# Gated delta-rule layer on one Trainium2 core: block-inverse shares between residual and state, and an order of their own for the fill steps

## The chip, the cores and the metric

The kernel runs on one core of one Trainium2 chip. The metric is device time in microseconds. Engines: PE is TensorE (matmuls; PEld its weight loads), DVE VectorE, ACT ScalarE, POOL GpSimd, SP the engine that issues the DMAs. Each engine executes its own list of instructions in order and waits on semaphores for the others.

## What is computed

One layer: a layer norm, then a gated delta-rule attention (4 batches x 16 heads, 512 tokens, key and value width 128), multiplied by the silu of a mixture of experts, and added to the input. Cut to what matters here:

```python
mixed = silu(causal_conv4(xn @ W_qkv))            # q, k, v per head
q, k = l2norm(q) * 128 ** -0.5, l2norm(k)
for t in tokens:                                   # per batch and head
    S = S * exp(g_t)
    delta = (v_t - k_t @ S) * beta_t
    S = S + outer(k_t, delta)
    o_t = q_t @ S
o = rmsnorm(o * silu(xn @ W_z)) * norm_weight
x = x + (o @ W_out) * silu(moe(xn))
```

## The kernel before

`front` does the layer norm, the gates and the mixture of experts; the change leaves it alone. `mixer` does the attention, head by head: 64 heads (4 batches x 16), a pipeline of `LAST` = 83 steps. In step t head `a1 = t-1` is projected and convolved, head `a2 = t-2` is transposed, normed and masked, head `up = t-15` has its block inverse doubled in size on TensorE, head `hc = t-16` runs the recurrence, and heads `yq`, `yh` (one and two steps later) are normed and multiplied by `W_out`. So steps 0 to 15 only fill the pipeline, steps 16 to 64 have all parts, and the last ones drain it.

The recurrence goes over four chunks of 128 tokens. Per chunk a chain crosses four engines: `state_in` (PE, L874) reads the state with the keys; `residual` (DVE, L1191) makes the right-hand side; `solve` (PE, L887) multiplies by the inverted triangular matrix; `delta` (ACT, L1082) copies it out; `outputs` (PE, L898 and L902) makes the state's update and the chunk's output; `state` (DVE, L1201 for the first chunk, L1205 for the next two) updates the state, from which `state_in` of the next chunk reads. After chunk 3 `gated` (L1214) multiplies the output by the gate, and `norm` (L1220) starts its norm.

Beside that chain DVE has, per step: `conv` (L1163), three taps for each of key, query and value, the zeroth tap coming from ACT (`tap0`, L1013); `factors` (L1171 to L1175), four small instructions on the key norms, whose last one releases GpSimd's work on the head (`be`: L1341, L1343, the key scaling L1332 and then the weight split L1350); and `masked` (L1181), which scales the Gram matrices that PE makes (`grams`, L798), two chunks at a time. PE's `project` (L771) has two banks in turn: the value projection waits for the key's taps, the next key projection for the query's.

The triangular 32x32 diagonal blocks of eight heads (a group) are inverted together on DVE, column by column: `invert` takes two instructions a column, a multiply (L1249) and a subtract (L1251), both with two SBUF inputs. The 31 columns of a group are cut into 16 shares by the table `COLUMNS`; share k holds the columns from `COLUMNS[k]` to before `COLUMNS[k+1]`. `eliminate(c)` is called four times a step and picks the share from 4t + c - 41, so that share 0 comes at c = 1 of step 10, 18, 26 and so on, share 15 at c = 0 four steps later, and four of eight steps are free of shares, but for the last share at the head of a fifth. c = 1 is called the second slot here, c = 2 the third, c = 3 the fourth; in the kernel before they stand behind masks 0 and 1, behind masks 2 and 3, and at the step's end; c = 0 stands ahead of the first state. Share 0 also clears the tile.

The order on every engine is written out by hand in the loop over t; no planner changes it. In the fill steps PE's order before is: key and query transposes of a2 (`turn_k`, `turn_q`, L777), key and query projection of a1, two grams, value projection, two grams, value transposes of a2 (`turn_v`). ACT: key copy (L1036), silu of the value, squares of keys and queries (L990), `tap0` of the key, weight copy, `tap0` of the query, silu of the key, `tap0` of the value, silu of the query, value copy (`values`, L1050). The three kinds of transposes and the grams share one PSUM bank `B_t`, each waiting for the reader of the one before.

## Time and profile before

| | |
|---|---|
| timed runs, median of 2 | 1917.06 us (1914.72 to 1919.4) |
| the profiled execution | 1910.12 us |
| its span, first to last instruction | 1908.3 us |
| PE busy | 1579.8 us, 83% of the span |
| DVE busy | 1204.9 us, 63% |
| ACT busy | 968.2 us, 51% |
| POOL busy | 677.1 us, 35% |
| granted TensorE clock, mean | 0.932 of 2.4 GHz |

All durations below are of the profiled execution, in us unless marked ns. A row of a timeline has its start, how long it took, the engine, the line, the operation, the tile written and the tiles read, how many like it were merged, and in brackets the engine's idle time before it with what ended it. A busy share is an average over stages that are bound by different things, so stretches are read one by one.

### The profile page before, as it was taken

The page shows a single profiled execution, that of the slowest core. Times are in us where ns is not written, and L with a number is a line of the kernel's source. Part 1 is how long each engine was busy: PE and PEld are TensorE (multiplying, and loading weights), DVE is VectorE, ACT ScalarE, POOL GpSimd, SP SyncE. Part 2 cuts the span into 40 slices and gives each one's busy share as a digit, 9 for nine tenths or more (in the row PEclk, how much of TensorE's full clock was granted, in tenths as well). Part 3 has the DMA queues.
Part 4 walks back from the last instruction along what each step waited for, and adds up shares of the span by engine and source line. Part 5 has one row for each costly group of instructions (what it writes and reads, how often), then busy time and mean ns, then how long its engine had stood idle before and what let it go on. Part 6 is the DMA issues. An engine that isn't in the chain of part 4 may idle for free.

```text
span 1908.3 us, 34032 instructions
## 1 busy us (share of the span) xinstructions
PE 1579.8 (83%) x11488; PEld 1311.0 (69%) x11488; DVE 1204.9 (63%) x2464; ACT 968.2 (51%) x3139; POOL 677.1 (35%) x615
## 2 busy tenths in 40 slices
PE   4589999667668888988988898889789988977887
PEld 4367887545457667766877687678667766866775
DVE  6556555366795787677678767866885687645222
ACT  2332222355456556755666575567556655632443
POOL 0364332245334334433534343334333433411111
PEclk9999999878779999998999899999999998987999
DMA  3254444444457556645654665465456545543431
GB/s 119 81 174 140 129 140 138 131 141 147 146 178 241 163 174 202 220 153 165 194 180 163 207 210 164 163 196 183 155 191 215 180 152 175 165 144 119 121 116 45
DMA packets 257115, 306.24 MB, mean 160 GB/s; under 512 B 116272, under 2 KB 200880, under 8 KB 240560
## 3 DMA queue, kind: packets, MB, share of 16 engines
q1 hardware_dynamic: 256944, 304.08, 50.7%
q8 instruction: 93, 1.52, 0.3%
q14 instruction: 78, 0.64, 0.1%
HBM read 188.41 MB, written 115.61 MB: 159 GB/s over the span
## 4 chain that ended last, share of the span: by engine, by line
PE 44%; DVE 29%; issue 4%; ACT 3%; POOL 0%; DMA 0%; DVEq 0%; ACTq 0%; POOLq 0%
PE bank L771 10%; DVE mix_acc L1163 7%; DVE mix_tmp L1249 6%; DVE mix_xt L1251 5%; PE bank L911 5%; PE bank L798 5%; PE bank L777 4%; PE bank L887 3%; DVE mix_big L1181 3%; PE bank L827 3%; PE bank L874 2%; PE bank L862 2%; PE bank L892 2%; PE bank L898 2%; PE bank L902 2%
## 5 line engine op out<-in xcount | busy, mean ns | idle before, releaser
L1163 DVE SCALAR_TENSOR_TENSOR mix_acc<-bank,mix_cw,mix_acc 128x511 f32<-128x511 f32 (+2 forms) x576 | 429.1, 745 | 96.7 <-ACT mix_acc L1013 86.6
L1341 POOL TENSOR_TENSOR mix_kk<-mix_kk,mix_half 128x4 f32<-128x4 f32 x64 | 64.5, 1008 | 479.8 <-DVE mix_be L1175 479.8
L771 PE MATMUL bank<-mix_xh,mix_wl 128*128 128x512 f32 x384 | 182.6, 476 | 50.3 <-DVE mix_acc L1163 35.4
L1082 ACT ACTIVATE mix_dl<-bank 128x128 f32<-128x128 f32 x256 | 71.1, 278 | 266.0 <-PE bank L887 264.6
L1360 POOL TENSOR_TENSOR mix_rs<-mix_rs,mix_half 128x4 f32<-128x4 f32 x64 | 67.7, 1058 | 349.2 <-DVE mix_rs L1220 349.2
L1205 DVE SCALAR_TENSOR_TENSOR mix_st<-mix_st,gc,bank 128x128 f32<-128x128 f32 x128 | 44.5, 348 | 203.3 <-PE bank L898 203.3
L771 PE MATMUL bank<-mix_xl,mix_wh 128*128 128x512 f32 x384 | 163.4, 425 | 0.0
L771 PE MATMUL bank<-mix_xh,mix_wh 128*128 128x512 f32 x384 | 163.1, 425 | 0.0
L911 PE MATMUL bank<-mix_wo,mix_yt 128*128 128x256 f32 x512 | 158.2, 415 | 1.4 <-ACT mix_yt L1099 1.4
L1013 ACT ACTIVATE mix_acc<-bank,mix_cw 128x512 f32<-128x512 f32 x192 | 131.8, 686 | 46.9 <-PE bank L771 36.6
L874 PE MATMUL bank<-mix_st,mix_big 128*128 128x128 f32 x384 | 92.2, 324 | 67.0 <-DVE mix_st L1201 66.8
L798 PE MATMUL bank<-mix_big 128*128 128x256 f32 x512 | 144.1, 408 | 1.2 <-ACTq L1046 1.2
L887 PE MATMUL bank<-mix_r,mix_big 128*128 128x128 f32 x384 | 88.6, 314 | 67.3 <-DVE mix_r L1191 67.2
L1191 DVE SCALAR_TENSOR_TENSOR mix_r<-bank,ncum,mix_ld 128x128 f32<-128x128 f32 x192 | 66.8, 348 | 111.2 <-PE bank L874 109.4
L887 PEld LDWEIGHTS bank<-mix_r,mix_big 128*128 128x128 f32 x384 | 67.9, 202 | 98.2 <-DVE mix_r L1191 90.0
L771 PEld LDWEIGHTS bank<-mix_xh,mix_wl 128*128 128x128 f32 x384 | 80.3, 209 | 76.8 <-DVE mix_acc L1163 50.8
L228 POOL TENSOR_TENSOR moe_hl<-moe_h,moe_hh 128x512 fp32r<-128x512 f32 x56 | 75.9, 1357 | 154.4 <-ACT moe_hh L158 154.4
L827 PE MATMUL bank<-mix_wz,mix_xb 128*128 128x128 f32 x1024 | 125.2, 276 | 0.0
L1249 DVE TENSOR_TENSOR mix_tmp<-mix_nb,mix_xt 128x31 f32<-128x31 f32 (+15 forms) x248 | 121.7, 491 | 4.5
L1350 POOL TENSOR_TENSOR mix_wl<-mix_w,mix_wh 128x768 fp32r<-128x768 f32 x64 | 120.3, 1880 | 4.5 <-ACT mix_wh L1006 4.5
L874 PEld LDWEIGHTS bank<-mix_st,mix_big 128*128 128x128 f32 x384 | 65.3, 199 | 80.2 <-DVE mix_st L1201 70.4
L827 PEld LDWEIGHTS bank<-mix_wz,mix_xb 128*128 128x128 f32 x1024 | 119.9, 193 | 0.0
(175 smaller groups left out, 4194.1 us busy)
## 6 DMA issues: line engine op xcount, KB each, us to landing
spill_scratch<-mix_big SPq DMA_DIRECT2D x64, 1024.0 KB, 4.8
mix_ld<-spill_scratch SPq DMA_DIRECT2D x64, 1024.0 KB, 6.1
mix_w<-in_W_heads SPq DMA_DIRECT2D x64, 384.0 KB, 5.4
moe_eb<-eg_rows_scratch SPq DMA_DIRECT2D x64, 256.0 KB, 3.8
decay_scratch<-moe_e SPq DMA_DIRECT2D x64, 256.0 KB, 2.0
mix_e<-decay_scratch SPq DMA_DIRECT2D x64, 256.0 KB, 2.9
mix_cb<-cum_rows_scratch SPq DMA_DIRECT2D x64, 256.0 KB, 3.7
masked_scratch<-mix_big SPq DMA_DIRECT2D x64, 256.0 KB, 2.4
```

The lines of the kernel that those rows point to most:

```text
L771: last = nc.tensor.matmul(PJ[m % 2][:], w[:, a % 2, k, j, :], v[:, x, k, :], start=(i == 0), stop=(i == len(parts) - 1))
L777: last = nc.tensor.transpose(B_t[:, chunk(c)], src[:, chunk(c)], ident[:])
L798: nc.tensor.matmul(B_t[:, 256 * (c % 2):256 * (c % 2) + 256], BIG[:, k, chunk(c)], BIG[:, k:q + 1:q - k, chunk(c)], start=True, stop=True) ...
L827: last = nc.tensor.matmul(B_l[:, chunk(c)], xb[:, k, chunk(c)], WZ[:, n % 2, k, :], start=(k == 0), stop=(k == KT_ - 1))
L874: nc.tensor.matmul(B_c[:, chunk(1)], key(n)[:, chunk(c)], ST[:, c % 2], start=True, stop=True).then_inc(S["ks"], 1)
L887: nc.tensor.matmul(B_c[:, chunk(0)], u_of(n, c), rhs, start=True, stop=True).then_inc(S["dl"], 1)
L911: nc.tensor.matmul(B_y[c // 2][:, DM * (c % 2):DM * (c % 2) + DM], YT[:, n % 2, chunk(c)], WO[:, n % 3, :], start=(h == 0 and c % 2 == 0), ...
L1013: nc.scalar.activation(ACC[:, j], PJ[m % 2][:], ACT.Copy, scale=CW[:, a % 4, NTAP * j + 3:NTAP * j + 4]).then_inc(S["t0"], 1)
L1163: nc.vector.scalar_tensor_tensor(out=ACC[:, j, i:NTOK], in0=PJ[m % 2][:, 0:NTOK - i], scalar=CW[:, a % 4, NTAP * j + 3 - i:NTAP * j + 4 - ...
L1249: link(nc.vector.tensor_tensor(prod, bc(NB[:, j:j + 1, j + 1:BL], [P, j + 1, m]), bc(XT[:, 0:j + 1, j:j + 1], [P, j + 1, m]), ALU.mult))
L1251: ins = nc.vector.tensor_tensor(XT[:, 0:j + 1, j + 1:BL], XT[:, 0:j + 1, j + 1:BL], prod, ALU.subtract)
L1350: nc.gpsimd.tensor_tensor(WL[:, t % 2], W[:, t % 2], WH[:, t % 2].bitcast(FP32), ALU.subtract).then_inc(S["wl"], 1)
```

## The change

Nothing is computed otherwise. Five things move.

1. `COLUMNS`: share 0 has column 0 alone (was 0 and 1), share 1 columns 1 to 3 (was 2 and 3), share 12 none (was 22), share 13 columns 22 and 23 (was 23).
2. On DVE, from step 16 on, the second and third slot stand between the first two taps and the state (were behind the masks), the fourth ahead of the gate product (was behind the norm).
3. On DVE, from step 16 on, the factors stand right behind residual 1 (were behind state 1).
4. Steps 0 to 15 have an order of their own on PE, ACT and DVE: PE begins with the key projection; ACT begins with the key's tap, and copies the values of head t-3 there, a step later than before; DVE does the three taps of each part in one piece and masks 2 and 3 behind the value's taps.
5. In step 16 ACT makes up for the values of head 13.

```diff
-COLUMNS = (0, 2, 4, 5, 9, 10, 11, 12, 15, 16, 17, 19, 22, 23, 24, 26, BL - 1)
+COLUMNS = (0, 1, 4, 5, 9, 10, 11, 12, 15, 16, 17, 19, 22, 22, 24, 26, BL - 1)
...
             for t in range(LAST):
                 a1, a2, up, hc, yh = t - 1, t - 2, t - DEPTH + 1, t - DEPTH, t - DEPTH - 2
+                if t < DEPTH:
+                    if live(a1):
+                        project(a1, KEY)
+                    if live(a2):
+                        turn_k(a2)
+                        turn_q(a2)
+                    if live(up):
+                        level(up, 0, None)
+                    if live(a1):
+                        project(a1, QRY)
+                    if live(a2):
+                        grams(a2, 0)
+                    if live(up):
+                        level(up, 1, None)
+                    if live(a1):
+                        project(a1, VAL)
+                    if live(up):
+                        level(up, 2, None)
+                    if live(a2):
+                        grams(a2, 2)
+                    if live(up):
+                        level(up, 3, None)
+                    if live(a2):
+                        turn_v(a2)
+                    continue
...
+                if t < DEPTH:
+                    if live(a1):
+                        tap0(a1, KEY)
+                    if live(t - 3):
+                        values(t - 3)
+                    if live(a2):
+                        keys(a2)
+                        silu(a2, VAL)
+                        squares_of_keys(a2)
+                    if live(a1):
+                        tap0(a1, QRY)
+                    if live(a2):
+                        queries(a2)
+                    if live(up):
+                        level(up, 0)
+                    split_weights(t)
+                    if live(up):
+                        level(up, 1)
+                    if live(a1):
+                        silu(a1, KEY)
+                        tap0(a1, VAL)
+                    if live(up):
+                        level(up, 2)
+                    if live(a1):
+                        silu(a1, QRY)
+                    if live(up):
+                        level(up, 3)
+                    if t == NH - 1:
+                        split_tokens(1)
+                    continue
+
+                if t == DEPTH:
+                    values(t - 3)
...
+                if t < DEPTH:
+                    eliminate(0)
+                    if live(a1):
+                        conv(a1, KEY, (1, 2, 3))
+                    if live(a2):
+                        factors(a2)
+                    eliminate(1)
+                    if live(a1):
+                        conv(a1, QRY, (1, 2, 3))
+                    if live(a2):
+                        masked(a2, 0)
+                        masked(a2, 1)
+                    eliminate(2)
+                    if live(a1):
+                        conv(a1, VAL, (1, 2, 3))
+                    if live(a2):
+                        masked(a2, 2)
+                        masked(a2, 3)
+                    eliminate(3)
+                    continue
+
...
                 if live(hc):
                     residual(hc, 1)
+                if live(a2):
+                    factors(a2)
                 if live(a1):
                     conv(a1, KEY, (1, 2))
+                eliminate(1)
                 if live(hc):
                     state(hc, 1)
-                if live(a2):
-                    factors(a2)
                 if live(a1):
                     conv(a1, KEY, (3,))
                 if live(a2):
                     masked(a2, 0)
                     masked(a2, 1)
-                eliminate(1)
 
                 if live(hc):
                     residual(hc, 2)
                 if live(a1):
                     conv(a1, QRY, (1, 2))
+                eliminate(2)
                 if live(hc):
                     state(hc, 2)
...
-                eliminate(2)
 
                 if live(hc):
                     residual(hc, 3)
                 if live(a1):
                     conv(a1, VAL, (1, 2, 3))
+                eliminate(3)
                 if live(hc):
                     gated(hc)
                 if live(yq):
                     norm(yq)
-                eliminate(3)
```

Below, what stands in a row on an engine. First VectorE in a step of the full pipeline with a share in the second slot, from residual 1 (mix_r) over the factors (mix_kk, mix_bb, mix_be), the key's taps (mix_acc), state 1 (mix_st) and masks 0 and 1 (mix_big) to the share (mix_tmp, mix_xt), before:

```order
L1191 SCALAR_TENSOR_TENSOR mix_r<-bank,ncum,mix_ld 128x128
L1163 SCALAR_TENSOR_TENSOR mix_acc<-bank,mix_cw,mix_acc 128x511
L1163 SCALAR_TENSOR_TENSOR mix_acc<-bank,mix_cw,mix_acc 128x510
L1205 SCALAR_TENSOR_TENSOR mix_st<-mix_st,gc,bank 128x128
L1171 TENSOR_SCALAR mix_kk<-mix_ssk 128x4
L1172 RECIPROCAL mix_bb<-mix_kk 128x4
L1173 TENSOR_TENSOR mix_bb<-mix_bb,beta 128x4
L1175 TENSOR_TENSOR mix_be<-mix_bb,mix_e 128x4
L1163 SCALAR_TENSOR_TENSOR mix_acc<-bank,mix_cw,mix_acc 128x509
L1181 SCALAR_TENSOR_TENSOR mix_big<-bank,mix_bb,mix_e 128x2x128 x2
L1249 TENSOR_TENSOR mix_tmp<-mix_nb,mix_xt 128x256
L1251 TENSOR_TENSOR mix_xt<-mix_xt,mix_tmp 128x16x16
```

The same place on VectorE in the changed kernel, whose line numbers are 59 higher there:

```order
L1250 SCALAR_TENSOR_TENSOR mix_r<-bank,ncum,mix_ld 128x128
L1230 TENSOR_SCALAR mix_kk<-mix_ssk 128x4
L1231 RECIPROCAL mix_bb<-mix_kk 128x4
L1232 TENSOR_TENSOR mix_bb<-mix_bb,beta 128x4
L1234 TENSOR_TENSOR mix_be<-mix_bb,mix_e 128x4
L1222 SCALAR_TENSOR_TENSOR mix_acc<-bank,mix_cw,mix_acc 128x511
L1222 SCALAR_TENSOR_TENSOR mix_acc<-bank,mix_cw,mix_acc 128x510
L1308 TENSOR_TENSOR mix_tmp<-mix_nb,mix_xt 128x256
L1310 TENSOR_TENSOR mix_xt<-mix_xt,mix_tmp 128x16x16
L1264 SCALAR_TENSOR_TENSOR mix_st<-mix_st,gc,bank 128x128
L1222 SCALAR_TENSOR_TENSOR mix_acc<-bank,mix_cw,mix_acc 128x509
L1240 SCALAR_TENSOR_TENSOR mix_big<-bank,mix_bb,mix_e 128x2x128 x2
```

The factors and the share have moved ahead of state 1; the key's third tap now follows state 1 directly.

VectorE in a fill step, from the query's taps to the step's end, before (masks are mix_big, taps mix_acc):

```order
L1163 SCALAR_TENSOR_TENSOR mix_acc<-bank,mix_cw,mix_acc 128x511
L1163 SCALAR_TENSOR_TENSOR mix_acc<-bank,mix_cw,mix_acc 128x510
L1163 SCALAR_TENSOR_TENSOR mix_acc<-bank,mix_cw,mix_acc 128x509
L1181 SCALAR_TENSOR_TENSOR mix_big<-bank,mix_bb,mix_e 128x2x128 x2
L1163 SCALAR_TENSOR_TENSOR mix_acc<-bank,mix_cw,mix_acc 128x511
L1163 SCALAR_TENSOR_TENSOR mix_acc<-bank,mix_cw,mix_acc 128x510
L1163 SCALAR_TENSOR_TENSOR mix_acc<-bank,mix_cw,mix_acc 128x509
```

The same in the changed kernel:

```order
L1222 SCALAR_TENSOR_TENSOR mix_acc<-bank,mix_cw,mix_acc 128x511
L1222 SCALAR_TENSOR_TENSOR mix_acc<-bank,mix_cw,mix_acc 128x510
L1222 SCALAR_TENSOR_TENSOR mix_acc<-bank,mix_cw,mix_acc 128x509
L1240 SCALAR_TENSOR_TENSOR mix_big<-bank,mix_bb,mix_e 128x2x128 x2
L1222 SCALAR_TENSOR_TENSOR mix_acc<-bank,mix_cw,mix_acc 128x511
L1222 SCALAR_TENSOR_TENSOR mix_acc<-bank,mix_cw,mix_acc 128x510
L1222 SCALAR_TENSOR_TENSOR mix_acc<-bank,mix_cw,mix_acc 128x509
L1240 SCALAR_TENSOR_TENSOR mix_big<-bank,mix_bb,mix_e 128x2x128 x2
```

Before, the masks behind the query's taps are the second pair, and the value's taps end the step; in the changed kernel they are the first pair, and the second pair ends the step behind the value's taps.

TensorE in a fill step, from the last two grams (mix_big, 128x256) over the value transposes (mix_vt) and the key and query transposes (ident, mix_big) to the key projection (mix_xh, mix_xl), before:

```order
L798 MATMUL bank<-mix_big 128x256 x2
L777 MATMUL bank<-ident,mix_vt 128x128 x4
L777 MATMUL bank<-ident,mix_big 128x128 x8
L771 MATMUL bank<-mix_xh,mix_wl 128x512
L771 MATMUL bank<-mix_xl,mix_wh 128x512
```

The same in the changed kernel:

```order
L798 MATMUL bank<-mix_big 128x256 x2
L777 MATMUL bank<-ident,mix_vt 128x128 x4
L771 MATMUL bank<-mix_xh,mix_wl 128x512
L771 MATMUL bank<-mix_xl,mix_wh 128x512
L771 MATMUL bank<-mix_xh,mix_wh 128x512
L771 MATMUL bank<-mix_xh,mix_wl 128x512
L771 MATMUL bank<-mix_xl,mix_wh 128x512
L771 MATMUL bank<-mix_xh,mix_wh 128x512
L777 MATMUL bank<-ident,mix_big 128x128 x8
```

The key projection of the next head now stands between the value transposes of one head and the key transposes of the next.

## Rows read from the trace of the kernel before

**Rows 1.** Busy time of stretches: us from:to, length, then each engine (instructions), clock, DMA.
```profile
399.10:594.90 195.80, 136.64 (x592) 102.66 (x591) 140.22 (x288) 108.56 (x336) 85.25 (x80) 0.82 0.55 169
...
1101.20:1157.60 56.40, 54.30 (x469) 47.05 (x468) 34.46 (x78) 40.06 (x139) 25.22 (x24) 1.00 0.58 183
1157.60:1278.50 120.90, 100.11 (x781) 83.84 (x781) 90.77 (x195) 67.06 (x230) 43.62 (x40) 0.93 0.55 176
1165.80:1172.70 6.90, 6.14 (x23) 5.23 (x24) 3.17 (x8) 2.51 (x11) 0.09 (x1) 0.51 0.15 41
```

**Rows 2.** Groups by line, whole run: busy us, mean ns | idle before, releasers.
```profile
L874 PE MATMUL bank<-mix_st,mix_big 128*128 128x128 f32 x384 | 92.2, 324 | 67.0 <-DVE mix_st L1201 66.8 <-DVE mix_st L1205 0.2
...
L887 PE MATMUL bank<-mix_r,mix_big 128*128 128x128 f32 x384 | 88.6, 314 | 67.3 <-DVE mix_r L1191 67.2
...
L1214 DVE TENSOR_TENSOR mix_og<-bank,mix_sz 128x512 f32<-128x512 f32 x64 | 44.0, 687 | 33.0 <-PE bank L902 32.5
```

**Rows 3.** Timeline of VectorE, two steps without a share yet.
```profile
1127.78 0.35 DVE L1205 SCALAR_TENSOR_TENSOR mix_st<-mix_st,gc,bank 128x128 f32<-128x128 f32 x1 [1.17 <-PE bank L898]
...
1156.69 0.35 DVE L1191 SCALAR_TENSOR_TENSOR mix_r<-bank,ncum,mix_ld 128x128 f32<-128x128 f32 x1 [2.55 <-PE bank L874]
1157.61 1.53 DVE L1163 SCALAR_TENSOR_TENSOR mix_acc<-bank,mix_cw,mix_acc 128x511 f32<-128x511 f32 x2 [0.56 <-ACT mix_acc L1013]
1160.06 0.35 DVE L1205 SCALAR_TENSOR_TENSOR mix_st<-mix_st,gc,bank 128x128 f32<-128x128 f32 x1 [0.92 <-PE bank L898]
```

**Rows 4.** Timeline of TensorE, steps 42 and 43: waits for VectorE.
```profile
1161.81 0.50 PE L771 MATMUL bank<-mix_xh,mix_wl 128*128 128x512 f32 x1 [0.37 <-DVE mix_acc L1163]
...
1166.56 0.80 PE L887 MATMUL bank<-mix_r,mix_big 128*128 128x128 f32 x2 [3.09 <-DVE mix_r L1191]
...
1192.26 0.49 PE L887 MATMUL bank<-mix_r,mix_big 128*128 128x128 f32 x2 [0.96 <-DVE mix_r L1191]
```

**Rows 5.** Timeline of VectorE and GpSimd around the second-slot share of step 43.
```profile
1188.16 0.17 DVE L1171 TENSOR_SCALAR mix_kk<-mix_ssk 128x4 f32<-128x4 f32 x1
...
1188.86 0.74 DVE L1163 SCALAR_TENSOR_TENSOR mix_acc<-bank,mix_cw,mix_acc 128x509 f32<-128x509 f32 x1
...
1190.30 0.37 DVE L1249 TENSOR_TENSOR mix_tmp<-mix_nb,mix_xt 128x220 f32<-128x220 f32 x1
1190.38 1.19 POOL L1332 TENSOR_TENSOR mix_big<-mix_big,mix_be 128x512 f32<-128x512 f32 x1
...
1190.71 1.11 DVE L1251 TENSOR_TENSOR mix_xt<-mix_xt,mix_tmp 128x220 f32<-128x220 f32 x1
...
1191.54 1.97 POOL L1350 TENSOR_TENSOR mix_wl<-mix_w,mix_wh 128x768 fp32r<-128x768 f32 x1
```

**Rows 6.** Timeline of TensorE in a fill step: value transposes, key projection, value projection.
```profile
433.25 0.63 PE L777 MATMUL bank<-ident,mix_vt 128*128 128x128 f32 x4 [1.36 <-DVE mix_big L1181]
...
436.81 0.78 PE L771 MATMUL bank<-mix_xh,mix_wl 128*128 128x512 f32 x1
...
443.06 0.50 PE L771 MATMUL bank<-mix_xh,mix_wl 128*128 128x512 f32 x1 [1.45 <-DVE mix_acc L1163]
...
446.94 0.63 PE L777 MATMUL bank<-ident,mix_vt 128*128 128x128 f32 x4 [1.36 <-DVE mix_big L1181]
```

**Rows 7.** Timeline of ScalarE in the same fill step.
```profile
433.92 0.60 ACT L1050 ACTIVATE mix_big<-bank 128x512 f32<-128x512 f32 x1 [0.93 <-PE bank L777]
...
437.78 0.28 ACT L990 ACTIVATE mix_jk<-bank 128x128 f32<-128x128 f32 x1 [0.17 <-ACT mix_jk L990]
...
439.40 0.69 ACT L1013 ACTIVATE mix_acc<-bank,mix_cw 128x512 f32<-128x512 f32 x1 [0.48 <-PE bank L771]
...
444.75 0.69 ACT L1013 ACTIVATE mix_acc<-bank,mix_cw 128x512 f32<-128x512 f32 x1 [1.08 <-PE bank L771]
```

**Rows 8.** Timeline of VectorE in the same fill step: query taps, masks 2 and 3.
```profile
443.70 2.31 DVE L1163 SCALAR_TENSOR_TENSOR mix_acc<-bank,mix_cw,mix_acc 128x511 f32<-128x511 f32 x3
445.93 0.87 DVE L1181 SCALAR_TENSOR_TENSOR mix_big<-bank,mix_bb,mix_e 128x256 f32<-128x256 f32 x2
```

## The prediction

> **What bounds the kernel now.** I read the busy times by stretch first, then the groups of instructions by line for the waits, then the timelines of VectorE and TensorE in a quiet step, in a step with a share of the block inverse, and in a step that only fills the pipeline.
>
> The stretches [rows 1] show three regimes after the mixture-of-experts front, which the change does not touch. Steps 3 to 15 fill the pipeline: 195.8 us for 13 steps, TensorE busy 70%. In the full pipeline, three steps without a share take 56.4 us, 18.8 each, with TensorE busy 54.3 us of it: TensorE bounds them. The five steps 42 to 46, four of which carry shares, take 120.9 us, which is 26.9 us above five quiet steps; TensorE's work is the same, it waits. This group of five recurs six times in the full pipeline, once in the fill and once in the drain. The granted clock of the five steps is 0.93 against 1.00: 14% of 120.9 us, some 17 us, ran at 1.2 GHz instead of 2.4.
>
> Where TensorE waits is in the groups by line [rows 2]: 67.2 us before L887 (the solve, for VectorE's residual) and 66.8 us before L874 (the state read, for VectorE's first state), over eight groups some 8.4 and 8.3 us each. Together 16.7 us, and what the lower clock costs brings it near the 26.9.
>
> VectorE in a quiet step [rows 3] has room exactly where the change wants it: behind residual 1 at 1156.69 it waits 0.56 us for the key's first tap from ScalarE, then after two taps 0.92 us for state 1; before state 2 it waits 1.17 us. A share that stands after the masks, as now, uses none of that: it delays the next residual by its full length. TensorE shows that in step 42 (3.09 us idle) and in step 43 (0.96 us) [rows 4]. In every step it also waits 0.37 us at the value projection for the key's third tap, which VectorE gives late because the factors stand before it [rows 4].
>
> **Shares and factors moved, full pipeline.** The factors take 0.70 us (1188.16 to 1188.86) [rows 5]. Behind residual 1 they start at +0.26 and end at +0.96, where the key's taps start anyway (+0.92, [rows 3]): their cover is the wait for ScalarE, and it costs 0.05 us at most. Then the third tap stands right behind state 1, and the 0.37 us wait goes. Nothing else is late there: TensorE goes on to the projection from the state read. Of 48 steps I count 30, those without a second-slot share: 30 x 0.37 = 11 us. If the cover were gone, 0.70 us a step, 34 us.
>
> Second-slot shares (behind residual 1) begin at +0.96 + 1.45 (two taps) = +2.41; state 1 is due at +3.37 (1156.69 to 1160.06, [rows 3]). A column costs two instructions of some 0.4 us. But GpSimd has been released by the same factors, 2.14 us before the share both now (1188.16 to 1190.30 [rows 5]) and afterwards (0.70 + 1.45). So what happens to the pair now is what I expect then: the multiply goes first, the key scaling starts 0.08 us later, the subtract waits for it and takes 1.11 us [rows 5]. The pair lasts 1.55 us and state 1 comes at +3.95, 0.6 late. TensorE's own work leads it to the state read only at about +4.3: the value projection at 1161.81 waited from 1161.44 [rows 4], and the read's two matmuls (some 0.5) come right before that, 0.9 behind state 1. So the 0.6 is hidden but for 0.1, and the third tap, late by the same, takes back the 0.37 us that I did not count for these steps. Of the new table, two of four such shares have one column, one none, and the first, which also clears the tile, one instead of two. Its column meets GpSimd's weight split (1.97 us [rows 5]); I leave 1.5 us of its 3.09.
>
> The Trainium skill ("SBUF — State Buffer", section "Who interferes with whom") says that a VectorE instruction with two SBUF inputs and a GpSimd instruction that reads SBUF exclude each other, and whichever is issued first holds on to the end. The 1.11 us of the subtract agree, against 0.37 for the multiply of the same size [rows 5]; by this rule the 0.08 us decides the order, which is the second rival below.
>
> Third-slot shares (behind residual 2) begin 1.45 us after the taps start and have the 1.17 us of [rows 3]: one column (0.8 us, no GpSimd work there) is hidden, two or three overrun by 0.3 to 0.5, of which TensorE sees some 0.3. So of the 8.4 us before L887 some 2.2 stay per group (1.5 + 0.1 + 0.6): 6.2 gained, times six 37 us.
>
> Fourth-slot shares move ahead of the gate product and the norm. In the full pipeline VectorE does the same amount before the first state; only residual 3 and the value taps come some 0.4 us earlier against TensorE in three steps of a group: 1.2 x 6 = 7 us off L874. The rest of L874's wait stays. Queued behind such a share are the gate product, the norm and the output weights; the gate product's next user on TensorE, the first output of the next head, stands behind that head's solve, transposes and gate projection, and GpSimd's scaling of the output has a whole step.
>
> The clock: behind the 3.09 us idle time 6.9 us ran at 0.51 [rows 1]. With 1.5 us idle there (behind the 0.96 us of step 43 no such stretch stands) I expect 2.4 GHz, worth up to 3.4 us; I take 2.5, 15 us over six groups. Full pipeline: 11 + 37 + 7 + 15 = 70 us. Its bounds are 88 (all of L887's wait gone, the clock in full) and rival three's 35.
>
> **Drain.** In the last steps no convolution fills VectorE, and the gate product waits 33.0 us over the run [rows 2], by my reading of the timeline almost all of it there. Four fourth-slot shares of one to two columns (0.8 each, six columns) hide in it: 4.7 us off the first state. 1.3 us from the first share and some 3 from the clock, as in one group of the full pipeline: 9 us. Its bounds are 3 (half of the shares, no clock) and 16 (the clock thrice).
>
> **Fill steps.** Here the profile speaks against the change. A fill step is a loop, now 13.7 us (value transposes at 433.25 and 446.94, [rows 6]). It runs through key and query transposes, squares, the key's taps, masks. In the new order masks 2 and 3 stand behind the value's taps, and the value transposes wait for masks, and the next key projection stands behind them: all three projections enter the loop. By the same rows: value transposes 0.63, key projection to its tap on ScalarE 1.69 [rows 6, 7], tap 0.69, from the values' copy through both transposes and the key squares to the query squares 3.86 (433.92 to 437.78, [rows 7]), the query's tap between them 0.69 and some 0.3 for its projection, squares 1.3 (437.78 to 438.92, where the wait before 439.40 begins, and a semaphore), two grams 0.5, value projection to tap 1.69 [rows 6, 7], tap and hand-over 0.72, three taps on VectorE 2.23, masks to the value transposes 1.01 [rows 8]. That is 15.3 us at 2.4 GHz. At 1.2 GHz a projection takes 2.59 instead of 1.69 (436.81 to 439.40, [rows 6, 7]); with all three so, and the hand-overs, some 18.8. TensorE would stand idle 2 to 3.6 us in this loop while squares and value taps run, which is near the 3.09 us that lowered the clock, so I take 16.7, between. Shares no longer add their length in steps 10 to 13, since VectorE's 10.8 us a step (140.22 / 13, [rows 1]) leave 5.9 free, but in the third slot they meet GpSimd's weight split: some 10 us in all. 13 x 16.7 + 10 = 227 against 195.8: 31 us lost, with bounds +5 (loop 15, shares 6) and +60 (18.8, 12).
>
> **Sum.** The profiled execution took 1910.1 us, 1.8 more than its span. 1910.1 - 70 - 9 + 31 = 1862. The two timed runs have a median 7 us above the profiled one, so 1869 us.
>
> **Rivals.**
> One: the clock holds in the fill. For it: the fill runs at 0.82 now [rows 1]. Against: the new loop has longer idle times. Then the fill costs 8, and the time is 1846.
>
> Two: GpSimd comes first. If the taps start 0.1 us later than I think, the key scaling starts ahead of the share's multiply, the subtract waits for the weight split, and state 1 comes at +5.8: TensorE idles 1.95 us where it now idles 0.96. Two shares a group, 3.9 us x 6 = 23: 1892. For it: a margin of 0.08 us. Against: the same margin holds in every group now.
>
> Three: the gain returns at L874. If the first state, and not the residuals, sets the pace of a share step, earlier work only waits longer there. Then the 37 and 15 us shrink to a third: 35 us more, 1904. For it: 66.8 us of wait there now. Against: it is a second wait in series, which an earlier residual does not lengthen.
>
> Four, the slower one: rival two with the clock. If second-slot shares stop TensorE for over 2 us, the clock falls behind each, as behind the 3.09 us now; three times a group 3.4 us, and the dip that I count as gone stays: 1892 + 61 + 15 = 1968. It decides somewhere between the 0.96 us idle behind which the clock stayed and the 3.09 behind which it fell [rows 4]. Against: rival two's 1.95 is not 3.09, and rival two must come first.
>
> **How the numbers follow.** Forecast 0.50 (its own range 1850 to 1890), one 0.20, two 0.15, three 0.10, four 0.05. About 2% either way, 1879 to 1955, is what a measurement of this kernel can tell from no change. Of the forecast's 0.50 some 0.37 lie below 1879, with rival one 0.57 faster; rival four 0.05 slower; 0.38 within. The range from 1838 to 1912 leaves out rival four and the far ends.
>
> **What would show it.** Right: the wait of L887 for the residual falls from 67 to some 25 us; the 0.37 us wait at the value projection is gone in quiet steps (18.4 us each); share groups take some 110 us; the multiply behind the key's taps is fast and the subtract slow; fill steps take 15 to 18 us with the value transposes waiting for masks longer than 1.36 us. Wrong: fill steps at or below 13.7 us; a slow multiply there; L874's wait well above 67 us.

## The result, and the profile after

The changed kernel takes 1858.32 us (median of 2 runs, 1855.98 to 1860.65) against 1917.06: a ratio of 0.969, 95% interval 0.962 to 0.977. It is faster. Its profiled execution took 1860.65 us, with a span of 1858.9, 49.4 below that of the kernel before. Steps are counted here from the start of the key's first tap on VectorE.

Stretches of the changed kernel (us from:to, length, then each engine with its instructions, granted clock, DMA share, GB/s): the fill from step 3, the full pipeline (steps 16 to 63), three quiet steps, the five steps 42 to 46, the drain.

```profile
394.20:651.10 256.90, 169.32 (x604) 120.80 (x605) 144.97 (x293) 108.81 (x356) 86.43 (x81) 0.69 0.44 133
651.10:1606.70 955.60, 879.13 (x7466) 760.05 (x7465) 737.83 (x1654) 641.98 (x2203) 414.80 (x386) 0.98 0.64 202
1110.20:1164.70 54.50, 53.51 (x469) 46.81 (x468) 34.18 (x79) 40.01 (x139) 25.22 (x24) 1.00 0.63 195
1164.70:1269.50 104.80, 93.67 (x782) 80.72 (x781) 87.59 (x197) 67.01 (x231) 43.38 (x40) 0.97 0.64 202
1606.70:1858.90 252.20, 210.49 (x1856) 179.67 (x1854) 90.76 (x247) 96.66 (x361) 45.00 (x44) 0.88 0.36 111
```

The same two late stretches of the kernel before:

```profile
594.90:1652.40 1057.50, 916.61 (x7466) 775.64 (x7465) 759.11 (x1653) 642.62 (x2204) 416.09 (x386) 0.96 0.58 182
1652.40:1908.30 255.90, 208.31 (x1856) 177.69 (x1854) 91.48 (x250) 96.84 (x361) 45.11 (x44) 0.88 0.36 110
```

Against [rows 1], the fill went from 195.8 to 256.9 us (+61), with the granted clock down from 0.82 to 0.69; the full pipeline from 1057.5 to 955.6 (-102); the drain from 255.9 to 252.2 (-4). Step 3 also starts 5 us earlier (394.2 for 399.1), since the key's projection stands first in a step of the new order; the start of step 16 moves from 594.9 to 651.1. These make the 49 us. So a gain of 102 us stands beside a loss of 61 in the fill, or of 56 counted to the start of step 16.

Groups by line over the whole run, which answer to [rows 2]:

```profile
L874 PE MATMUL bank<-mix_st,mix_big 128*128 128x128 f32 x384 | 90.7, 319 | 64.7 <-DVE mix_st L1260 53.5 <-DVE mix_st L1264 10.3
...
L887 PE MATMUL bank<-mix_r,mix_big 128*128 128x128 f32 x384 | 82.8, 299 | 13.8 <-DVE mix_r L1250 13.8
```

The wait for the residual fell from 67.3 to 13.8 us. The wait at the state read hardly changed in sum, but 10.3 us of it are now for state 1 (L1264): the shares that stood ahead of residual 2 stand ahead of state 1.

The second-slot share of step 43, VectorE and GpSimd, which answers to [rows 5]:

```profile
1187.04 0.35 DVE L1250 SCALAR_TENSOR_TENSOR mix_r<-bank,ncum,mix_ld 128x128 f32<-128x128 f32 x1 [0.58 <-PE bank L874]
...
1189.44 0.38 DVE L1308 TENSOR_TENSOR mix_tmp<-mix_nb,mix_xt 128x220 f32<-128x220 f32 x1
1189.52 1.19 POOL L1412 TENSOR_TENSOR mix_big<-mix_big,mix_be 128x512 f32<-128x512 f32 x1
1189.85 1.11 DVE L1310 TENSOR_TENSOR mix_xt<-mix_xt,mix_tmp 128x220 f32<-128x220 f32 x1
...
1190.99 0.35 DVE L1264 SCALAR_TENSOR_TENSOR mix_st<-mix_st,gc,bank 128x128 f32<-128x128 f32 x1
```

The multiply starts 0.08 us ahead of GpSimd's key scaling, the subtract takes 1.11 us, and state 1 comes 3.95 us behind residual 1, as the prediction worked out.

A fill step of the changed kernel, which answers to [rows 6 to 8]:

```profile
436.41 0.69 ACT L1039 ACTIVATE mix_acc<-bank,mix_cw 128x512 f32<-128x512 f32 x1 [1.61 <-PE bank L771]
...
438.23 2.08 PE L798 MATMUL bank<-mix_big 128*128 128x256 f32 x4 [1.85 <-ACTq L1072]
...
442.90 0.69 ACT L1039 ACTIVATE mix_acc<-bank,mix_cw 128x512 f32<-128x512 f32 x1 [3.24 <-PE bank L771]
443.62 2.31 DVE L1222 SCALAR_TENSOR_TENSOR mix_acc<-bank,mix_cw,mix_acc 128x511 f32<-128x511 f32 x3 [2.40 <-ACT mix_acc L1039]
445.85 0.87 DVE L1240 SCALAR_TENSOR_TENSOR mix_big<-bank,mix_bb,mix_e 128x256 f32<-128x256 f32 x2
446.87 0.63 PE L777 MATMUL bank<-ident,mix_vt 128*128 128x128 f32 x4 [2.47 <-DVE mix_big L1240]
449.98 0.69 ACT L1039 ACTIVATE mix_acc<-bank,mix_cw 128x512 f32<-128x512 f32 x1 [5.88 <-PE bank L771]
```

From the bottom up: the key's tap waits for the key projection behind the value transposes, these wait 2.47 us for masks behind the value's taps, and these for the value projection. All three projections are in the loop. The step is 19.4 us long (431.3 to 450.7, from one step's first key tap to the next one's).

### The profile page after: what moved, and what is told of

Read it like the earlier page. It is cut to its first block, busy times and chain, and to the rows that moved or that the text cites. A ratio compares the mean times of both kernels' runs of the same rounds, so it can differ in the third digit from the quotient of the medians.

```text
span 1858.9 us, 34079 instructions
## 1 busy us (share of the span) xinstructions
PE 1572.5 (85%) x11488; PEld 1312.0 (71%) x11488; DVE 1187.6 (64%) x2464; ACT 963.3 (52%) x3139; POOL 675.9 (36%) x615
## 4 chain that ended last, share of the span: by engine, by line
PE 41%; DVE 24%; ACT 8%; issue 7%; POOL 0%; DMA 0%; ACTq 0%; DVEq 0%; POOLq 0%
PE bank L771 10%; DVE mix_acc L1222 8%; DVE mix_xt L1310 5%; PE bank L911 5%; DVE mix_tmp L1308 5%; PE bank L798 4%; PE bank L777 4%; PE bank L827 3%; ACT mix_jk L1016 3%; PE bank L874 3%; PE bank L887 3%; DVE mix_big L1240 2%; PE bank L862 2%; PE bank L892 2%; DVE mix_r L1250 1%
## 5 line engine op out<-in xcount | busy, mean ns | idle before, releaser
L771 PE MATMUL bank<-mix_xh,mix_wl 128*128 128x512 f32 x384 | 188.5, 491 | 19.3 <-POOL mix_wl L1430 15.1
L798 PE MATMUL bank<-mix_big 128*128 128x256 f32 x512 | 151.0, 422 | 26.3 <-ACTq L1072 26.3
L1436 POOL TENSOR_TENSOR mix_big<-mix_big,mix_cb 128x512 f32<-128x512 f32 x64 | 81.2, 1269 | 251.8 <-PE bank L798 251.8
L771 PE MATMUL bank<-mix_xh,mix_wh 128*128 128x512 f32 x384 | 169.9, 442 | 0.0
L771 PE MATMUL bank<-mix_xl,mix_wh 128*128 128x512 f32 x384 | 168.2, 438 | 0.0
L874 PE MATMUL bank<-mix_st,mix_big 128*128 128x128 f32 x384 | 90.7, 319 | 64.7 <-DVE mix_st L1260 53.5
L1421 POOL TENSOR_TENSOR mix_kk<-mix_kk,mix_half 128x4 f32<-128x4 f32 x64 | 64.7, 1010 | 198.4 <-DVE mix_be L1234 198.4
L798 PEld LDWEIGHTS bank<-mix_big 128*128 128x128 f32 x512 | 100.1, 215 | 47.2 <-ACTq L1072 35.7
L1264 DVE SCALAR_TENSOR_TENSOR mix_st<-mix_st,gc,bank 128x128 f32<-128x128 f32 x128 | 44.5, 348 | 136.2 <-PE bank L898 135.2
L1310 DVE TENSOR_TENSOR mix_xt<-mix_xt,mix_tmp 128x31 f32<-128x31 f32 (+15 forms) x248 | 115.0, 464 | 8.5
L874 PEld LDWEIGHTS bank<-mix_st,mix_big 128*128 128x128 f32 x384 | 64.3, 196 | 79.0 <-DVE mix_st L1260 57.2
L186 DVE TENSOR_TENSOR moe_h<-bank,moe_sg 128x512 f32<-128x512 f32 x56 | 38.7, 691 | 125.3 <-issue 54.3
```

Of the source, the lines that this page charges most:

```text
L771: last = nc.tensor.matmul(PJ[m % 2][:], w[:, a % 2, k, j, :], v[:, x, k, :], start=(i == 0), stop=(i == len(parts) - 1))
L798: nc.tensor.matmul(B_t[:, 256 * (c % 2):256 * (c % 2) + 256], BIG[:, k, chunk(c)], BIG[:, k:q + 1:q - k, chunk(c)], start=True, stop=True) ...
L874: nc.tensor.matmul(B_c[:, chunk(1)], key(n)[:, chunk(c)], ST[:, c % 2], start=True, stop=True).then_inc(S["ks"], 1)
L1310: ins = nc.vector.tensor_tensor(XT[:, 0:j + 1, j + 1:BL], XT[:, 0:j + 1, j + 1:BL], prod, ALU.subtract)
L1436: nc.gpsimd.tensor_tensor(g, g, CB[:, a2 % 2], ALU.mult).then_inc(S["qg"], 1)
```

## The experiments

Timed results, each against the kernel before in the same rounds (its median 1915 to 1921 us):

| kernel | median us | ratio, 95% interval |
|---|---|---|
| changed kernel | 1858.3 | 0.969 (0.962 to 0.977) |
| steady_only | 1805.4 | 0.940 (0.936 to 0.944) |
| fill_only | 1969.2 | 1.025 (1.019 to 1.030) |
| fill_masks_first | 1814.1 | 0.944 (0.941 to 0.948) |
| fill_spare_matmuls | 1831.0, one run | |
| factors_only | 1852.3 | 0.965 (0.961 to 0.968) |
| shares_only | 1847.9 | 0.963 (0.959 to 0.966) |
| old_table | 1804.9 | 0.941 (0.936 to 0.947) |
| fourth_back | 1815.4 | 0.945 (0.942 to 0.949) |
| share_behind_pool | 1805.3 | 0.942 (0.937 to 0.947) |
| share_behind_pool4 | 1847.6 | 0.964 (0.960 to 0.968) |
| masks_first_spare | 1797.2 | 0.937 (0.933 to 0.941) |
| masks_first_spare_table | 1788.9 | 0.932 (0.927 to 0.937) |

### The two halves apart

steady_only takes the `if t < DEPTH` branches of TensorE and ScalarE out again, and gives VectorE's the old order (the diff shows a part); fill_only puts the three branches into the kernel before.

```diff
-                if t < DEPTH:
-                    if live(a1):
-                        project(a1, KEY)
...
-                        conv(a1, KEY, (1, 2, 3))
+                        conv(a1, KEY, (1, 2))
                     if live(a2):
                         factors(a2)
+                    if live(a1):
+                        conv(a1, KEY, (3,))
```

> The changed kernel with steps 0 to 15 in the old order on all three engines (the new table, the moved shares and the moved factors from step 16 on stay). If the two halves of the change are independent, steps 3 to 15 take the old 196 us instead of 257, steps 16 to 63 keep their 956 us and the drain its 252: 1858 - 56 = 1802 us, a ratio of 0.940 to the kernel before. Rival: part of the gain of the full pipeline came from the fill order (a slow fill lets GpSimd and the DMAs run ahead, and the pipeline starts with everything in time); then steps 16 to 63 take more than 970 us and the whole lies above 1815 us.

> The kernel before with the new order of steps 0 to 15 alone (old table, shares and factors in their old places from step 16 on). If the halves are independent, the fill costs what it cost in the changed kernel: 1917 + 56 = 1973 us, a ratio of 1.029, with L887 still waiting some 67 us for the residual and quiet steps at 18.8 us. Rival, as for the first run: the full pipeline gains by the new fill order, then steps 16 to 63 take under 1045 us.

Fill and full pipeline of steady_only:

```profile
399.80:595.80 196.00, 135.01 (x593) 101.23 (x592) 141.72 (x293) 108.65 (x337) 85.03 (x80) 0.83 0.54 169
595.80:1553.50 957.70, 880.46 (x7466) 760.99 (x7465) 738.20 (x1654) 642.80 (x2203) 414.90 (x386) 0.98 0.64 201
```

and of fill_only:

```profile
393.30:649.20 255.90, 167.67 (x603) 120.11 (x604) 141.01 (x288) 108.80 (x356) 87.08 (x81) 0.68 0.45 135
649.20:1705.10 1055.90, 915.11 (x7466) 774.39 (x7465) 759.26 (x1653) 642.76 (x2203) 415.62 (x386) 0.96 0.58 183
```

1805 and 1969 us, against 1802 and 1973 expected. Each of these stretches takes what it takes in the kernel that it comes from, within some 2 us: the halves are independent. The new fill order is a plain loss, and without it the change is worth 6%.

### The fill: masks or clock

```diff
-                    if live(a1):
-                        conv(a1, VAL, (1, 2, 3))
                     if live(a2):
                         masked(a2, 2)
                         masked(a2, 3)
+                    if live(a1):
+                        conv(a1, VAL, (1, 2, 3))
```

> The changed kernel with masks 2 and 3 ahead of the value's taps on VectorE in steps 0 to 15, all else as in the changed kernel. By my theory of the fill these two masks put the value's taps into the loop, and so all three projections: without them 15.3 - 1.7 (value projection to tap) - 0.7 (tap) - 2.2 (three taps) + 1.6 (the second grams and their masks in series) = 12.3 us a step at 2.4 GHz and some 15 at 1.2 GHz, so steps 3 to 15 take 165 to 195 us and the whole 1770 to 1800 us. Rival: the loop is set by the key projection that now stands behind the value transposes, not by the masks; then a step stays above 17 us, and the whole above 1825.

fill_masks_first, two fill steps (6 and 8) of the same instructions:

```profile
437.90:454.90 17.00, 11.93 (x38) 8.33 (x38) 9.08 (x17) 7.76 (x27) 6.34 (x6) 0.70 0.44 132
470.30:483.40 13.10, 8.05 (x38) 5.86 (x38) 9.02 (x18) 7.76 (x26) 6.36 (x6) 1.00 0.54 168
```

The two masks did put the value's taps into the loop: 61 us of loss shrink to 21 (fill 216.7 us), and 56 to 14 counted to the start of step 16. But the time is 1814, above the 1800 expected, because most steps ran like the first of these rows; it is below the rival's 1825 as well. The same 38 matmul rows take 13.1 us at a granted clock of 1.00 and 17.0 at 0.70. TensorE is idle for 5.1 us in both, so the difference is in the matmuls themselves.

The next run tries the clock by itself: the changed kernel with spare matmuls ahead of two waits of TensorE.

```diff
+            def spare(n):
+                for i in range(n):
+                    nc.tensor.matmul(B_y[0][:], XH[:, 0, 0, chunk(0)], XH[:, 0, 1, :], start=True, stop=True)
...
+                        spare(4)
                         grams(a2, 0)
...
+                        spare(6)
                         turn_v(a2)
```

> The changed kernel with ten spare matmuls (128x512, into a bank that nothing reads before step 18) in each fill step: four ahead of the first two grams, six ahead of the value transposes, where TensorE waits 1.85 and 2.47 us for other engines. They compute nothing that is used. If the low clock is what lifts the fill step from the 15.3 us that I added up to the measured 19.8, then with less idle time the granted clock of steps 3 to 15 rises from 0.69 to over 0.85 and a step takes 15 to 17 us: 30 to 50 us less, in spite of the added work. Rival: the loop is longer for reasons of its own (semaphore hand-overs that I left out); then the clock may rise, but a step still takes over 18.5 us. A third result, no change of the clock, would leave it open.

Its fill:

```profile
393.70:619.40 225.70, 160.61 (x734) 119.83 (x735) 147.66 (x293) 109.00 (x356) 87.20 (x81) 0.91 0.50 150
```

130 matmuls more, and the fill is 31 us shorter than the changed kernel's 256.9, at 0.91 for 0.69. Steps 4 to 9 take 15.2 to 16.7 us instead of 18.7 to 20.4; steps 3 and 7, which ran at 1.00 throughout, take 15.2. So the loop that I added up (15.3 us at 2.4 GHz) is there, and the low clock makes the rest of these steps. Both edits together:

> The changed kernel with both edits of the fill together: masks 2 and 3 ahead of the value's taps, and spare matmuls that compute nothing that is used, four ahead of the first grams and three ahead of the value transposes. With masks first alone, the same fill steps took 13.1 us where the granted clock was full and 16 to 17 where it was not. Theory: with the idle time filled the clock stays up, most fill steps take 13.1 to 13.7 us, and shares in steps 10 to 13 cost little: steps 3 to 15 take 180 to 190 us against 196 with the old fill order and 217 with masks first alone, the whole 1780 to 1792 us. Rival: the low clock is not from these waits (the transposes' waits of 1.36 and 0.78 us remain), the clock stays near 0.77 and the fill above 205 us: 1805 to 1815.

```profile
391.40:588.50 197.10, 143.46 (x694) 105.77 (x695) 147.32 (x292) 109.50 (x356) 86.55 (x81) 0.95 0.56 171
417.60:430.70 13.10, 9.66 (x45) 7.18 (x45) 9.02 (x18) 7.75 (x26) 6.37 (x6) 1.00 0.59 173
```

The clock holds (0.95), and steps 3 to 9, without a share, take 13.1 to 14.7 us (13.1 to 13.7 expected); but the whole fill takes 197 us, not 180 to 190. Steps 10 to 13 take 15.7 to 19.7 us, 17.7 in the mean, where they take 17.3 in steady_only: with masks first the steps with shares are the longer ones again. Step 15, which ends in a step of the old order, takes 20.6 us for 15.2. Counted to the start of step 16 the fill is 7 us ahead of steady_only's (588.5 for 595.8), but the 1797 us can't be told from its 1805: the intervals overlap.

### The factors alone, the shares alone

```diff
                     residual(hc, 1)
+                if live(a2):
+                    factors(a2)
                 if live(a1):
                     conv(a1, KEY, (1, 2))
                 if live(hc):
                     state(hc, 1)
-                if live(a2):
-                    factors(a2)
```

> The kernel before with the factors alone moved behind residual 1 (old table, shares behind the masks, old fill). Quiet steps fell from 18.8 to 18.2 us in the changed kernel, where I had priced the wait at 0.37. Theory: a wait costs more than the idle time that the trace puts before the instruction, since a matmul that follows without a wait starts some 0.25 us after the one before, half of that one's own length; the value projection started 0.85 us behind the state read before and 0.25 after, so the wait cost 0.60. Then quiet steps take 18.2 here too, and in the 30 steps without a second-slot share the gain is 18 us, in the others nothing (the second-slot share behind the masks holds residual 2 as before): 1917 - 18 = 1899 us, ratio 0.991. Rival: 0.37 is the price of the factors and the other 0.25 a step came with the shares or with the clock: quiet steps 18.4, 1906 us.

Three quiet steps and the share group of factors_only:

```profile
1075.30:1129.80 54.50, 53.51 (x469) 46.83 (x468) 34.21 (x79) 40.03 (x139) 25.22 (x24) 1.00 0.63 195
1129.80:1240.50 110.70, 95.04 (x782) 80.64 (x781) 87.52 (x196) 67.30 (x231) 42.77 (x40) 0.97 0.61 190
```

The quiet steps are the theory's: 54.50 / 3 = 18.17. Where the 0.60 comes from is in two rows of TensorE, of the kernel before,

```profile
1123.34 0.49 PE L874 MATMUL bank<-mix_st,mix_big 128*128 128x128 f32 x2
1124.19 0.49 PE L771 MATMUL bank<-mix_xh,mix_wl 128*128 128x512 f32 x1 [0.37 <-DVE mix_acc L1163]
```

and of the changed kernel:

```profile
1131.66 0.49 PE L874 MATMUL bank<-mix_st,mix_big 128*128 128x128 f32 x2
1131.91 0.48 PE L771 MATMUL bank<-mix_xh,mix_wl 128*128 128x512 f32 x1
```

Without a wait the projection starts 0.25 us behind the read, inside the read's own 0.49; with it, 0.85. The idle column counts from the read's end and shows 0.37 of the 0.60.

But 1852 us is far below the 1899 expected: the share group fell from 120.9 to 110.7 us with the shares where they were. Of TensorE's idle time in the full pipeline 39 us are gone, 18 at the projections and 21 at the solve (52.1 to 31.3); the second part I had not expected. In the two steps looked at (42 and 43) its mechanism is on GpSimd. The first share of step 42, before:

```profile
1160.93 0.17 DVE L1175 TENSOR_TENSOR mix_be<-mix_bb,mix_e 128x4 f32<-128x4 f32 x1
...
1163.54 1.80 POOL L1350 TENSOR_TENSOR mix_wl<-mix_w,mix_wh 128x768 fp32r<-128x768 f32 x1
...
1163.82 1.56 DVE L1249 TENSOR_TENSOR mix_tmp<-mix_nb,mix_xt 128x31 f32<-128x31 f32 x1
...
1166.56 0.80 PE L887 MATMUL bank<-mix_r,mix_big 128*128 128x128 f32 x2 [3.09 <-DVE mix_r L1191]
```

and in factors_only:

```profile
1129.74 0.17 DVE L1175 TENSOR_TENSOR mix_be<-mix_bb,mix_e 128x4 f32<-128x4 f32 x1
...
1132.35 1.84 POOL L1373 TENSOR_TENSOR mix_wl<-mix_w,mix_wh 128x768 fp32r<-128x768 f32 x1
...
1135.31 0.19 DVE L1249 TENSOR_TENSOR mix_tmp<-mix_nb,mix_xt 128x31 f32<-128x31 f32 x1
...
1136.68 0.49 PE L887 MATMUL bank<-mix_r,mix_big 128*128 128x128 f32 x2 [1.66 <-DVE mix_r L1191]
```

The factors release GpSimd 3.4 us earlier (the last one starts 0.87 us behind residual 1, where it started at 4.24), so its weight split is over when the share begins: the multiply takes 0.19 instead of 1.56 us, and the solve waits 1.66 instead of 3.09. In step 43 the subtract takes 0.39 instead of the 1.11 of [rows 5]. I had counted the factors as 0.70 us of VectorE and not asked what a share gains when GpSimd is done sooner.

shares_only undoes the same diff in steady_only:

> The kernel of the first run (steady changes alone, 1805 us) with the factors back behind state 1; shares in their new places, new table, old fill. Quiet steps go back to 18.8 us. Theory: shares and factors add up, so 1805 + 18 to 29 us (0.6 us in 30 or in all 48 steps) = 1823 to 1834 us. GpSimd is then released by the factors behind the share instead of ahead of it, so subtract and multiply of the second slot both take some 0.38 us, where the subtract now takes 1.11. Rival: the shares need the factors moved (the factors and the third tap, pushed behind share and state 1, stop TensorE at the value projection in every second-slot step by over a microsecond): then above 1840.

Its quiet steps are back at 18.8 (56.4 us for three), its second-slot pair takes 0.38 and 0.39 as expected. The time is 1848, within the rival's range, but not by the rival's mechanism alone: in the full pipeline TensorE waits 21.7 us for taps at the projections (2.7 in steady_only), 0.8 to 0.9 us in each first share step and mostly 0.42 in the other second-slot steps, where the rival said over a microsecond in each. The collision has moved into the third slot (step 43); what that costs was not measured by itself:

```profile
1164.82 1.84 POOL L1373 TENSOR_TENSOR mix_wl<-mix_w,mix_wh 128x768 fp32r<-128x768 f32 x1
1165.43 1.48 DVE L1249 TENSOR_TENSOR mix_tmp<-mix_nb,mix_xt 128x231 f32<-128x231 f32 x1
```

Each edit alone is worth some 70 us, both 116: they overlap, since both shorten the wait for the residuals (67.3 us before, 46.1 with the factors alone, 14.1 with the shares alone).

### Table and fourth slot

old_table is steady_only with the first table of the change's diff; fourth_back moves `eliminate(3)` behind `norm(yq)` again.

> The kernel of the first run (steady changes alone, 1805 us) with the old table of columns: two columns instead of one in the first second-slot share of a group, one instead of none in the last. Theory: the first share then holds state 1 for another 1.0 to 1.5 us (its second column beside GpSimd's weight split), which the read behind it on TensorE sees in full, 1.7 us of wait becoming some 3, with one stretch at 1.2 GHz a group; the last share's single column is hidden but for 0.1. So 6 x (1.3 + 0 to 2) and the drain: 1805 + 8 to 22, 1813 to 1827 us. Rival: the read has room for the second column too and the table is worth nothing: 1803 to 1808.

> The kernel of the first run (steady changes alone, 1805 us) with the fourth slot back behind the norm, at the step's end. I had counted its move at 7 us off L874 in the full pipeline, and 4.7 in the drain, where it hides in the gate product's wait. Theory as predicted: 1805 + 12 = 1817 us, L874's wait for the first state about 7 us larger. Rival: its place is worth nothing in the full pipeline, where VectorE does the same amount before the first state (the gate product does not wait there): then 1805 to 1810, the drain alone. A second rival: the gate product waits for the last output also in the full pipeline's share steps, then more than 20 us.

The old table takes 1804.9 us: nothing that can be measured, as its rival said. L874's wait for state 1 grows by 3 us, less than the theory's 8. The fourth slot's 1815 is near the 1817 expected, but its interval overlaps steady_only's. The waits are steadier than the time: in the drain the state read waits 14.0 us for the first state instead of 9.7 (4.7 expected), in the full pipeline 46.4 instead of 43.9 (7 expected).

### Rival two, made on purpose

```diff
                     factors(a2)
+                    late(4 * t - 40)
...
+            def late(s):
+                g, k = divmod(s, 4 * GH)
+                if 0 <= g < GROUPS and k in (4, 8):
+                    for i in range(4):
+                        nc.vector.tensor_scalar(late_t[:, i], beta[:, 0:NCH], 1e-6, None, ALU.add)
```

> The kernel of the first run (steady changes alone, 1805 us) with one added VectorE instruction of 128x4 (some 0.2 us with its gap) between the factors and the key's taps, in the two steps of a group whose second slot has a column beside GpSimd's key scaling (steps 43, 44 and so on); it writes a tile that nothing reads. This is rival two of the prediction, made on purpose: in the 1805 us kernel the share's multiply starts 0.08 us before GpSimd's key scaling, with the added instruction some 0.1 us after it. Theory: the order flips, the multiply waits for the key scaling (1.4 instead of 0.38 us) and the subtract for the weight split (some 1.9 instead of 1.11), state 1 comes 1.8 us later, and of that TensorE sees 1.2 to 1.8: steps 43 and 44 take 21.0 to 21.6 and 21.9 to 22.5 us instead of 19.8 and 20.7, in all 12 to 16 such steps 1805 + 15 to 28 = 1820 to 1833 us, more where the clock falls. Rival: the margin does not decide, because GpSimd's instruction and the share alternate or TensorE has room: steps 20.0 and 20.9, 1805 to 1809 us.

> As the run with one added instruction, with four of them. One took only 0.07 us of VectorE's time (the instructions do not depend on each other and overlap), so the multiply still started 0.01 us ahead of GpSimd's key scaling, and nothing flipped: 1805 us. Four should take some 0.28 us, so that the key scaling starts 0.2 us ahead of the multiply. Theory: now the order flips, the multiply takes 1.2 to 1.4 us (it waits for the key scaling, which takes 1.04) and the subtract some 1.9 (it waits for the weight split) if GpSimd's next instruction comes first again; state 1 comes 1.2 to 2.1 us later than in the 1805 us kernel, of which 0.28 is the added instructions. Steps 43 and 44 take 20.8 to 21.6 and 21.7 to 22.5 us instead of 19.8 and 20.7: 1805 + 15 to 28 us. Rival: after the key scaling the multiply and the subtract both run ahead of the weight split, so that the pair ends when it ended before (1.55 us after its start, less the 0.2 that it starts later): 0 to 0.4 us a step, 1805 to 1812 us.

With one instruction (the diff without the loop) the order stood, by 0.01 us, and the time too: that run tells nothing of the rival. With four, step 43:

```profile
1157.13 0.38 DVE L1182 TENSOR_SCALAR mix_late<-beta 128x4 f32<-128x4 f32 x4
...
1158.66 1.04 POOL L1363 TENSOR_TENSOR mix_big<-mix_big,mix_be 128x512 f32<-128x512 f32 x1
1158.87 1.08 DVE L1256 TENSOR_TENSOR mix_tmp<-mix_nb,mix_xt 128x220 f32<-128x220 f32 x1
1159.66 1.95 POOL L1381 TENSOR_TENSOR mix_wl<-mix_w,mix_wh 128x768 fp32r<-128x768 f32 x1
1159.98 1.88 DVE L1258 TENSOR_TENSOR mix_xt<-mix_xt,mix_tmp 128x220 f32<-128x220 f32 x1
...
1162.29 0.49 PE L875 MATMUL bank<-mix_st,mix_big 128*128 128x128 f32 x2 [1.79 <-DVE mix_st L1212]
```

The order flips. Now GpSimd's scaling takes its 1.04 us and the multiply waits; the subtract waits for the weight split. The two instructions take 2.96 us instead of 1.49. The Trainium skill ("SBUF — State Buffer", section "Who interferes with whom") says that issue order decides which of the two blocks; the two orders agree, 0.38 and 1.11 us with the share first, 1.08 and 1.88 with GpSimd first.

The price is more than expected, 42 us and not 15 to 28: steps 43 and 44 take 23.2 and 23.7 us for 19.8 and 20.7. The stretch behind the 1.79 us wait says why:

```profile
1162.30:1165.70 3.40, 3.23 (x9) 2.46 (x10) 3.35 (x7) 0.63 (x1) 0.00 (x0) 0.60 0.19 44
```

The granted clock is 0.60 there, where the whole of step 43 ran at 1.00 in steady_only. Over the full pipeline TensorE's idle time is 98 us for 77, and some 113 us ran at 1.2 GHz for 41. The four added instructions themselves hold VectorE for only 0.30 us in this step.

### Another table

> The same, and a table with one column fewer in two of the four first slots of a group and two fewer in a third's place: (0, 1, 4, 5, 8, 9, 11, 12, 15, 16, 18, 20, 23, 24, 26, 28, 31), so that the first slots, which stand ahead of the first state, have 3, 3, 3 and 3 columns instead of 4, 3, 3 and 5, and the third slots 3, 2, 2 and 2 instead of 3, 1, 1 and 2. L874 still waits 44 us for the first state in the full pipeline. Theory: a column ahead of the first state costs its 0.8 us (0.4 to 0.5 for the short last ones), a second one in the third slot 0.3: per group 0.8 + 0.9 - 0.6 - 0.1 = 1.0 us, 6 to 8 us in all below the run before this one. Rival: as with the old table, where a column stands is worth nothing that can be measured, since a later wait takes over: within 3 us.

1789 us for 1797, with overlapping intervals: not settled. The mechanism is there, L874 waits 31.0 us for the first state in the full pipeline instead of 43.9, but the full pipeline took 957.5 us against 955.5, at 0.97 for 0.98. This kernel has the lowest median of all and is certainly below the changed kernel; steady_only, which adds no spare work, is the simplest that beats both the kernel before and the changed one.

## Why the prediction was right, and where it was wrong

The forecast was 1869 us, and the time is 1858. That it came so near is luck: two terms were too small by some 30 us each, on opposite sides.

**Shares and factors, full pipeline: 70 us forecast, 102 measured, above the bound of 88.** Direction and places were right: L887's wait, the 0.37 us wait, the order of multiply and subtract, state 1 at +3.95. The sum by rows: TensorE idle 1057.5 - 916.6 = 140.9 before and 76.5 after, so 64 us of idle time gone; the clock from 0.96 to 0.98, that is some 82 to 38 us at 1.2 GHz, worth some 22; the remaining 16 I put down to what the idle column leaves out, which no run takes apart. Three steps of the working failed.
- "Of 48 steps I count 30 ... 30 x 0.37 = 11 us." The wait is gone in nearly all 48 (in the full pipeline the projections wait 18.2 us for taps before, 3.1 after), and one is worth 0.60 to 0.63, as factors_only shows: 48 x 0.6 = 29 us.
- "So of the 8.4 us before L887 some 2.2 stay per group." None stays in the full pipeline; the 13.8 us left are in the drain. What I left there for the first share came back at L874 as the wait for state 1, 10.3 us.
- "Their cover is the wait for ScalarE, and it costs 0.05 us at most." True of VectorE, and blind to a gain: in factors_only the earlier release takes GpSimd out of the share's way, and the solve waits 21 us less in the full pipeline. Of this I had named only the distance from the factors to the share in the new order.

**The clock: "With 1.5 us idle there ... I expect 2.4 GHz".** Wrong for step 42 of the changed kernel: the state read waits 1.70 us for state 1 there, and from 1.2 us behind its start 3.5 us ran at 0.52:

```profile
1169.79 0.49 PE L874 MATMUL bank<-mix_st,mix_big 128*128 128x128 f32 x2 [1.70 <-DVE mix_st L1264]
...
1171.00:1174.50 3.50, 3.50 (x17) 2.88 (x15) 3.23 (x10) 0.33 (x2) 0.00 (x0) 0.52 0.71 244
```

But the same wait in the same step of steady_only left the clock at 1.00:

```profile
1116.83 0.49 PE L874 MATMUL bank<-mix_st,mix_big 128*128 128x128 f32 x2 [1.69 <-DVE mix_st L1205]
...
1118.00:1121.50 3.50, 3.50 (x25) 3.02 (x25) 3.28 (x10) 1.62 (x6) 0.00 (x0) 1.00 0.74 255
```

In the changed kernel the clock fell behind this wait in three of six groups (steps 34, 42 and 50), so the length of the wait alone does not decide it. The time at 1.2 GHz behind the first shares fell from 31 to 10 us in the full pipeline, worth some 10 and not 15. The rest of the clock's gain, 51 to 27 us, lies behind the first state's waits in the later share steps (3.25 us before and 2.93 now in step 45), which I had not counted.

**Table and fourth slot.** The table's part in the first share is not to be seen in the time (old_table). The fourth slot's 7 us off L874 are 2.5 by the waits, its 4.7 in the drain 4.3.

**Drain: 9 forecast, 4 measured.** Both kernels' drains ran at a granted clock of 0.88. The same code took 243.8 us in steady_only, at 0.92, and 252.2 in the changed kernel: the drain moves by more than the difference between 9 and 4, so neither number is shown to be wrong.

**Fill: 31 us forecast, 61 measured, at the bound of 60.** The loop was right: value transposes wait for masks (2.47 us, above 1.36), and at full clock a step takes the 15.2 us that I had added up as 15.3 (fill_spare_matmuls). The 10 us for shares were too many: steps 10 to 13 take 19.0 us in the mean and steps 4 to 9, without a share, 19.6. The step that failed is "so I take 16.7, between": some 60% of the fill ran at 1.2 GHz (0.69 granted), steps took 17 to 20 us but for the last, where I had named 15 to 18, and my own 18.8 was the nearer end. It counted the lower clock for the projections alone; four grams took 2.08 us in the step shown and 1.03 at full clock. The last step took 27.4 us for 15.2; some 5 us of that is counting, since it ends at a key's tap of the old order and so takes back the early start of step 3.

**Rivals.** One (the clock holds in the fill) is refuted by 0.69. Two did not occur; share_behind_pool4 shows that an order turned by 0.2 us brings it, and that it costs 42 us, not 23: the idle time of 21 us is the 23 expected, and rival four's clock comes with it, behind 1.79 us of idle time. Three: L874's wait went from 67.0 to 64.7, so the gain did not return there.

## What to carry to other kernels

When an instruction is moved, price first whom it releases: here four small instructions of 0.70 us set when GpSimd's 4 us of work begin, and that decided whether an inverse share took 0.8 or 2.2 us (four instructions of step 42). Measure a TensorE wait by the distance between starts, not by its idle time alone. And split a change by stage before keeping it: this one is a gain of 6% and a loss of some 2.5% that have nothing to do with each other.

## What the runs showed of the hardware

- The idle time before a matmul is less than the wait costs: 0.37 shown, 0.60 lost, since matmuls of 0.39 to 0.49 us (projections of 128x512, granted clock 1.00) start 0.23 to 0.25 apart when nothing stops them.
- The clock fell behind shorter idle time than I had expected, but not each time: behind 1.70 us in step 42 of the changed kernel (0.52 over 3.5 us) and behind 1.79 in share_behind_pool4 (0.60 over 3.4), and not behind 1.69 in step 42 of steady_only (1.00). In the fill, steps of the same instructions took 13.1 us at 1.00 and 17.0 at 0.70 with the same idle time, and adding ten matmuls to each step made the fill 31 us shorter (one run).
- An order of 0.08 us between two engines held in all twelve such steps of the changed kernel's full pipeline, and 0.2 us the other way, in all twelve of share_behind_pool4, cost 2% of the whole time.
- Four independent VectorE instructions of 128x4 (share_behind_pool4, step 43) start 0.07 us apart and hold the engine for 0.30 us, where the four factors, each using the result of the one before, take 0.70 [rows 5].
